# Scores of two heads issued together in two row groups, with PSUM banks handed out by the plan

### What does this kernel compute?

```python
def _L1_attn_ref(inputs, Wq, bq, Wk, bk, Wv, bv, Wo, bo):
    b = inputs.shape[0]
    q = _split_heads(inputs @ Wq + bq, b)      # (8, 8 heads, 256, 16)
    k = _split_heads(inputs @ Wk + bk, b)
    v = _split_heads(inputs @ Wv + bv, b)
    scores = jnp.einsum('bhqd,bhkd->bhqk', q, k) / jnp.sqrt(jnp.asarray(HEAD_DIM, dtype=jnp.float32))
    weights = jax.nn.softmax(scores, axis=-1)
    attn = jnp.einsum('bhqk,bhkd->bhqd', weights, v)
    concat = attn.transpose(0, 2, 1, 3).reshape(b, -1, EMBED_DIM)
    return concat @ Wo + bo

def reference(x, ...):
    x = _L0_conv_ref(x, ...)
    t = _to_tokens(x)
    t = t + _L1_attn_ref(_ln_t(t), ...)
    t = t + _L1_ffn_ref(_ln_t(t), ...)         # 8 experts, top 2
    return _from_tokens(t, x)
```

### What was edited?

S runs only for even units, and issues the matmuls of units u and u + 1 in turn: for each half of the queries one matmul on rows 0 to 63 and one on rows 64 to 127, each into the bank of its own unit, with one semaphore step for each unit. S stands in the plan as 0.55 us for two units, where it was 0.46 for each. The fixed banks are gone: while the plan is made, a stage of TensorE takes the bank (S takes two) that comes free first, out of all eight, and a list may hold as many as HOLDS says, S as many as two pairs of units. Waits for a bank go to the stage that held it, of whatever list. The leads that order the lists are other numbers.

```diff
--- before.py
+++ after.py
@@ -56,7 +56,10 @@
 
 SCORE, TURN, MIX = {}, {}, {}
 for _u in range(UNITS):
-    SCORE[f"S{_u}"] = (dict(pe=0.46, dve=0.59, act=0.9), [])
+
+
+    SCORE[f"S{_u}"] = ((dict(dve=0.59, act=0.9), [(f"S{_u - 1}", "pe")]) if _u % 2 else
+                       (dict(pe=0.55, dve=0.59, act=0.9), []))
     SCORE[f"R{_u}"] = (dict(dve=0.09, pool=1), [(f"S{_u}", "act")])
     TURN[f"T{_u}"] = (dict(pe=0.7, act=0.48), [(f"R{_u}", "pool")])
 for _k in range(GROUPS):
@@ -84,7 +87,8 @@
 KEEP_UP_TIME = 0.226
 P_BUFS = 4
 
-BANKS = dict(score=(0, 1), turn=(2,), mix=(3,), conv=(4, 5), pre=(6,), post=(7,))
+
+HOLDS = dict(score=2, turn=2, mix=1, conv=2, pre=2, post=1)
 
 
 TOPK = 2
@@ -114,8 +118,8 @@
 
 
 
-LEADS = dict(post=(-0.29, 0.06, -0.04, 3.33), weights=(0, 0, 0, -0.15), prepare=(-0.61, 0, 0, 0), mix=(-0.13, -0.18, 0.14, -0.07),
-             turn=(0.44, 0.1, 0.18, 0.35), score=(-0.08, 0.07, 0.08, 0.14), pre=(0.18, 0.06, 0.27, 0.06), conv=(0.64, 0.22, 0.13, 0.17))
+LEADS = dict(post=(0.585, 0.084, 0.11, 0.808), weights=(0.0, 0.0, 0.0, -0.885), prepare=(-1.659, 0.0, 0.0, 0.0), mix=(3.105, 0.68, 0.234, 0.2),
+             turn=(2.88, 0.769, 0.286, 0.362), score=(3.033, 0.689, 0.461, 0.355), pre=(3.191, 0.796, 0.68, 0.177), conv=(-0.39, 2.89, 3.123, 0.522))
 
 
 
@@ -135,20 +139,11 @@
 RINGS = {name: [(p, s) for p, s in in_order(name) if "pe" in stages[s][0]] for name, stages in LISTS.items()}
 
 
-def bank_number(name, n):
-
-    if name == "post" and RINGS[name][n][0] == NP - 1:
-        return (BANKS["post"] + BANKS["pre"])[n % 2]
-    return BANKS[name][n % len(BANKS[name])]
-
-
 def user_before(name, p, s):
 
     n = RINGS[name].index((p, s))
-    same = [k for k in range(n) if bank_number(name, k) == bank_number(name, n)]
-    if same:
-        return RINGS[name][same[-1]]
-    return None
+    held = 2 if name == "post" and p == NP - 1 else HOLDS[name]
+    return RINGS[name][n - held] if n >= held else None
 
 
 def list_of(s):
@@ -156,6 +151,12 @@
     kind = s.rstrip("0123456789")
     return {"S": "score", "R": "score", "T": "turn", "AV": "mix", "Wo": "mix"}.get(
         kind, "post" if s in POST else "conv" if s in LN1 else "pre")
+
+
+def reader(name, p, s):
+
+    kind = s.rstrip("0123456789")
+    return name, p, s, "dve" if kind in ("v", "gate", "mean", "bc") else list(LISTS[name][s][0])[-1]
 
 
 def plan():
@@ -188,7 +189,7 @@
                 last.append(("pre", p, "v", "dve"))
             if name == "pre" and s[0] in "qkv" and p >= 2:
 
-                last += [("score", p - 2, f"S{UNITS - 1}", "pe"), ("mix", p - 2, f"AV{GROUPS - 1}", "pe")]
+                last += [("score", p - 2, f"S{UNITS - 2}", "pe"), ("mix", p - 2, f"AV{GROUPS - 1}", "pe")]
             for engine, length in engines.items():
                 more = []
                 if engine == "pe":
@@ -196,7 +197,7 @@
                     user = user_before(name, p, s)
                     if user:
                         q, user = user
-                        more.append((name, q, user, list(stages[user][0])[-1]))
+                        more.append(reader(name, q, f"S{int(user[1:]) + 1}" if name == "score" else user))
                 g = UNITS * p + int(s[1:]) if name in ("score", "turn") else 0
                 if s[0] == "S" and name == "score" and engine == "act" and g >= P_BUFS:
                     more.append(("turn", (g - P_BUFS) // UNITS, f"T{(g - P_BUFS) % UNITS}", "pe"))
@@ -229,6 +230,8 @@
     for n in range(PREPARE):
         put("dve", "prepare", 0, f"Z{n}", 1.3, [("conv", 0, "normhi", "dve")])
     done, free_at, order = {}, {}, []
+
+    holder, banks, users = {}, {}, {}
     while any(queues.values()):
         best = None
         for (engine, name), queue in queues.items():
@@ -237,17 +240,30 @@
                 kept = KEEP_UP_TIME * KEEP_UP.get((key[1], key[2]), 0) * (engine == "pe")
                 begin = max([free_at.get(engine, 0) + kept]
                             + [done[x] + HOPS[x[3]] + SAME * (x[3] == engine) for x in needs])
+                taken = []
+                if engine == "pe":
+                    freed = sorted((done[holder[n][1]] + HOPS[holder[n][1][3]], n) if n in holder else (0, n)
+                                   for n in range(8) if n not in holder or holder[n][1] in done)
+                    taken = freed[:2 if name == "score" else 1]
+                    if len(taken) < (2 if name == "score" else 1):
+                        continue
+                    begin = max(begin, taken[-1][0])
                 rank = (begin - LEADS[name][key[1]], key[1])
                 if best is None or rank < best[0]:
-                    best = rank, engine, name, begin
-        _, engine, name, begin = best
+                    best = rank, engine, name, begin, [n for _, n in taken]
+        _, engine, name, begin, taken = best
         key, length, _ = queues[engine, name].pop(0)
         done[key] = free_at[engine] = begin + length
+        for k, n in enumerate(taken):
+            s = f"S{int(key[2][1:]) + k}" if name == "score" else key[2]
+            users[name, key[1], s] = holder[n][0] if n in holder else None
+            banks[name, key[1], s] = n
+            holder[n] = (name, key[1], s), reader(name, key[1], s)
         order.append((begin, engine, name, key[1], key[2]))
-    return sorted(order)
-
-
-PLAN = plan()
+    return sorted(order), banks, users
+
+
+PLAN, BANKS, USERS = plan()
 
 
 def build(nc, x, gn_w, gn_b, wq0, bq0, wk0, bk0, wv0, bv0, wp0, bp0,
@@ -436,16 +452,20 @@
         def bank_of(p, s, name=None):
 
             name = name or list_of(s)
-            return bank[bank_number(name, RINGS[name].index((p, s)))]
+            return bank[BANKS[name, p, s]]
 
         def stage_done(eng, p, s, name=None):
 
             name = name or list_of(s)
-            eng.wait_ge(ready_of[name], RINGS[name].index((p, s)) + 1)
+            if name == "score":
+                eng.wait_ge(score_ready, UNITS * p + int(s[1:]) + 1)
+            else:
+                eng.wait_ge(ready_of[name], RINGS[name].index((p, s)) + 1)
 
 
         gate_bank, lin_bank, ht_bank = bank[0:2], bank[2:4], bank[4:6]
         x_bank, y_bank = bank[6], bank[7]
+        slots_bank = next(b for n, b in enumerate(bank) if n not in (BANKS["post", NP - 1, "table"], BANKS["post", NP - 1, "xrows"]))
 
         def raw_of(e):
 
@@ -1175,7 +1195,7 @@
 
 
             dve.wait_ge(slots_turned, 1)
-            tlink(v.tensor_scalar(out_row[:], bank[3][:, 0:TILES], float(ROWS), None, ALU.add))
+            tlink(v.tensor_scalar(out_row[:], slots_bank[:, 0:TILES], float(ROWS), None, ALU.add))
             v.tensor_scalar(in_row[:], out_row[:], 1, None, ALU.logical_shift_right).then_inc(slots_ready, 1)
             for e in range(EARLY, E):
                 split(e)
@@ -1266,13 +1286,10 @@
 
             def free(name, p, s):
 
-                before_ = user_before(name, p, s)
-                if before_:
-                    q, user = before_
-                    sem_, per, value = (l0_read if name == "conv" and user in CONV else l1_read)(user)
+                if USERS[name, p, s]:
+                    held, q, user = USERS[name, p, s]
+                    sem_, per, value = (l0_read if held == "conv" and user in CONV else l1_read)(user)
                     pe.wait_ge(sem_, per * q + value)
-                elif bank_of(p, s, name) is bank[BANKS["pre"][0]] and name == "post":
-                    pe.wait_ge(l1_qk, 2 * HT * NP)
 
             def l0(p, s):
                 free("conv", p, s)
@@ -1356,13 +1373,20 @@
                         at = slice(t * 128, (t + 1) * 128)
                         i = mm3(o[:, at], ln_hi[:, at], ln_lo[:, at], wv_hi[:], wv_lo[:])
                 if s[0] == "S":
-                    b, hd = divmod(int(s[1:]), HEADS)
-                    t, rows = hd // 2, slice(hd % 2 * 64, hd % 2 * 64 + 64)
+                    u = int(s[1:])
+                    b, t = u // HEADS, u % HEADS // 2
+                    free("score", p, f"S{u + 1}")
                     pe.wait_ge(l1_qk, 2 * HT * p + 2 * t + 2)
                     for q in range(KT):
                         at = b * HW + q * 128
-                        i = m.matmul(o[:, q * HW:(q + 1) * HW], qk_st[p % 2][rows, 0, t, at:at + 128],
-                                     qk_st[p % 2][rows, 1, t, b * HW:(b + 1) * HW], start=True, stop=True)
+                        for k in range(2):
+                            rows = slice(64 * k, 64 * k + 64)
+                            i = m.matmul(bank_of(p, f"S{u + k}")[:, q * HW:(q + 1) * HW],
+                                         qk_st[p % 2][rows, 0, t, at:at + 128],
+                                         qk_st[p % 2][rows, 1, t, b * HW:(b + 1) * HW], start=True, stop=True)
+                            if q == KT - 1:
+                                i.then_inc(score_ready, 1)
+                    return
                 if s.startswith("AV"):
```

(5 more changed lines are left out.)

### What does the profiler show before the change?

The page is one execution under the profiler, slowest core; times in us unless marked ns, Lnnn a source line. Parts: engine busy times, 40 slices in busy tenths (PEclk is TensorE's granted clock), DMA queues, the critical chain, the costliest instruction groups (busy, mean ns, idle before and its releaser), DMA issues.

```text
span 424.9 us, 7449 instructions
## 1 busy us (share of the span) xinstructions
PE 366.4 (86%) x2252; PEld 265.6 (63%) x2277; DVE 306.7 (72%) x848; ACT 241.2 (57%) x631; POOL 211.9 (50%) x233
## 2 busy tenths in 40 slices
PE   6758779999999899999989768867999999999924
PEld 2344546676766665667656535334888988888812
DVE  3774557876766866887777982597888888888816
ACT  1133258798598778978777842502555454454404
POOL 5131335564475544466375370156477677776320
PEclk8688999999899999999999978879999999999965
DMA  5100000000000000000500357001111111110026
GB/s 132 27 3 2 0 0 2 1 2 2 0 2 0 2 1 27 2 1 2 149 26 1 100 150 223 25 0 37 30 49 43 38 46 40 46 41 23 18 78 220
DMA packets 19446, 16.89 MB, mean 40 GB/s; under 512 B 4778, under 2 KB 16306, under 8 KB 19408
## 3 DMA queue, kind: packets, MB, share of 16 engines
q1 hardware_dynamic: 16912, 12.21, 9.7%
q0 software_dynamic: 2496, 4.21, 3.3%
HBM read 12.66 MB, written 4.65 MB: 41 GB/s over the span
## 4 chain that ended last, share of the span: by engine, by line
PE 50%; DVE 26%; ACT 12%; issue 5%; DMA 3%; POOL 2%; SPq 0%; ACTq 0%; POOLq 0%; DVEq 0%
PE bank L1239 8%; PE bank L1240 6%; PE bank L1241 6%; PE bank L1462 6%; PE bank L1246 5%; ACT p L772 5%; PE bank L1453 4%; PE bank L1330 3%; DVE nmax L1054 3%; PE bank L1464 2%; DVE wf L1139 2%; PE bank L1364 2%; PE bank L1373 2%; ACT neg_hi L762 2%; ACT pt L782 2%
## 5 line engine op out<-in xcount | busy, mean ns | idle before, releaser
L664 POOL TENSOR_TENSOR p<-p,rinv 128x512 f32<-128x512 f32 x64 | 66.5, 1042 | 63.4 <-DVE rinv L1060 63.3
L1246 PE MATMUL bank<-idle_x 128*128 128x512 bf16 x229 | 77.4, 445 | 10.9 <-ACT pt L782 3.9
L772 ACT ACTIVATE p<-bank,nmax 128x256 f32<-128x256 f32 x128 | 60.2, 483 | 9.5 <-DVE nmax L1054 8.9
L1246 PEld LDWEIGHTS bank<-idle_x 128*128 128x128 bf16 x254 | 25.2, 111 | 49.5 <-issue 18.9
L681 POOL DMA_INDIRECT ys_dram<-diag,out_row x39 | 39.5, 1013 | 29.9 <-PE bank L1419 19.4
L674 POOL DMA_INDIRECT ln<-xs_dram,in_row x39 | 41.0, 1051 | 18.0 <-issue 11.3
L833 ACT ACTIVATE p<-bank 128x512 f32<-128x512 f32 x39 | 23.3, 599 | 42.0 <-PE bank L1241 42.0
L782 ACT COPY pt<-bank 128x512 f32<-128x512 f32 x64 | 38.2, 597 | 10.3 <-PE bank L1330 9.9
L1054 DVE TENSOR_REDUCE nmax<-bank 128x2 f32<-128x512 f32 x64 | 43.0, 672 | 0.8 <-PE bank L1364 0.8
L1330 PE MATMUL bank<-ident,p 128*128 128x128 f32 x256 | 39.2, 276 | 2.7 <-issue 1.4
L1193 DVE SCALAR_TENSOR_TENSOR p<-p,bank 128x512 f32<-128x512 f32 x39 | 26.8, 688 | 19.7 <-ACT p L833 19.6
(11 more groups left out here) (270 smaller groups left out, 951.9 us busy)
## 6 DMA issues: line engine op xcount, KB each, us to landing
pt<-ys_dram SPq DMA_DIRECT2D x4, 512.0 KB, 5.4
stream<-in_x SPq DMA_DIRECT2D x4, 256.0 KB, 3.4
xs_dram<-w_raw SPq DMA_DIRECT2D x4, 256.0 KB, 2.6
p<-in_L_ffn_W SPq DMA_DIRECT2D x4, 256.0 KB, 4.7
pt<-in_L_ffn_W SPq DMA_DIRECT2D x4, 256.0 KB, 3.9
out<-stream SPq DMA_DIRECT2D x4, 256.0 KB, 2.2
xc<-in_L_ffn_W SPq DMA_DIRECT2D x3, 256.0 KB, 2.7
sq<-in_L_ffn_V SPq DMA_DIRECT2D x3, 256.0 KB, 3.1
```

The costliest lines, as they stand in the source:

```text
L664: g.tensor_tensor(out=p1[:, u % P_BUFS], in0=p1[:, u % P_BUFS], op=ALU.mult, in1=rinv1[:, u, :].unsqueeze(2).to_broadcast([128, KT, HW])). ...
L772: a.activation(p1[:, u % P_BUFS, q], sc[:, q], ACT.Exp, bias=nmax1[:, u, q:q + 1], accum_out=sum1[:, u, q:q + 1]).then_inc(l1_exp, 1)
L1246: m.matmul(o[:], idle_x[:, 0:128], idle_x[:], start=True, stop=True)
```

### How long did it take before?

| | us |
|---|---|
| median of 3 runs | 426.61 (426.51 to 428.63) |
| the profiled execution, its own time | 426.69 |
| its span in the profile | 424.9 |
| TensorE matmul busy in the span | 366.4 (86%) |
| VectorE busy | 306.7 (72%) |
| ScalarE busy | 241.2 (57%) |
| GpSimd busy | 211.9 (50%) |

### Faster or slower?

New time over old: 0.9562, so faster.

The kernel takes 407.94 us (median of 4 runs, 406.96 to 409.5) against 426.56 us of before beside it; the ratio is 0.9562, 95% interval 0.951 to 0.9615.

A forecast was written before the change was run, and what follows sets the result against it. TensorE was taken to bound the attention stretch. About 7 us from the overlapping scores and 0.5 for the banks gave 426.6 - 7.5 = 419.1, stated as 419.0 us, range 411.5 to 425.5.

The forecast's parts named there:

- 0.55 us for the scores of two heads: Score matmuls in attention: overlapping row groups take two heads from 0.92 to 0.55 us, saving 12 us of TensorE over 32 pairs.
- 60% of 12 us: Share of the saved TensorE time expected to reach the kernel's end, about 7 us.
- TensorE sets the pace: Attention stretch: TensorE busy 46.6, 47.5 and 47.2 us of three 50 us windows, ScalarE about 41, VectorE 36 to 38.
- 0.5 us for the banks: Gain from banks given by the plan, against waits of 3.9 us behind the turned scores' copy and 0.8 behind exponentials.
- The rival: Attention: row groups do not overlap, bursts add some 0.06 us of ScalarE-chain waits per 64 heads; ends at 430; slower 0.09.

### Why was the prediction right in direction and wrong in size?

The main cause of the 18.6 us is the handing out of the PSUM banks, with the order of stages that it permits, and not the overlap of the scores. With single scores, free banks and a new order the kernel took 413.45 us against 426.99, that is 13.5 us; with the pairs alone, on fixed banks and with their own new order, it took 422.48 us, that is 4.5 us. The two sum to 18.0.

**That the pair overlaps, and what it costs.** The prediction took 0.55 us for the scores of two heads in place of 0.92, 12 us of TensorE. Measured are 0.44 to 0.50 us. By the busy time of the score matmuls, 30.5 us before and 15.8 after, it is 14.7 us, so the saving was sized a little low. About half of it is the overlap: with both heads of a pair on rows 0 to 63, and all else as in the changed kernel, the score matmuls were busy for 23.2 us. The other half comes with issuing four matmuls in one block. The Trainium skill, "TensorE: Matmul & The Clock Gate", section "Why this matters for your kernels", says that matmuls of small contraction that lie in distinct row groups run concurrently. The traces agree: with both heads on rows 0 to 63 the block takes 0.67 us, on two row groups 0.44.

**What of it reaches the end.** The prediction counted 60% of 12 us, 7 us. The pairs were worth 4.5 us on fixed banks (2.9 to 7.8 by the interval) and 5.5 us on free ones (413.45 to 407.94), so 7 was somewhat high, though not beyond the noise. In the profiles the stretch from the first score to the last projection (the end of the attention) became 7.4 us shorter between single scores and pairs on free banks, each with leads of its own (186.8 to 179.4), and the routing to experts behind it 2.1 us longer (32.0 to 34.1). The overlap by itself is less: with both heads of a pair on the same rows the time was 409.58 us, 1.6 us more for 7.4 us more of matmuls. The reason given, that TensorE sets the pace because it is busy 47 of 50 us, was too simple: where TensorE shed matmuls, a part of them turned into waits for other engines. In the kernel with pairs on fixed banks it was busy ten microseconds less between 60 and 210 us, but up to 262 us it waited 6.0 us for the copy of the turned scores and 5.0 for the exponentials, where the kernel before had 3.9 and 0.8 up to 260 us.

**What the banks are worth. Here the prediction failed.** It read 3.9 and 0.8 us of waits for a bank in the trace of the kernel before and put 0.5 us for the banks into its sum of 7.5; measured are 7.2 us with the old order and 13.5 with a new one. For these waits alone 0.5 was about right: with every engine in its old order and only the banks handed out freely, the first score came 0.7 us earlier, and the stretch from there to the last projection was 0.6 us shorter. But that kernel took 419.76 us in all, 7.2 us less, and 5.2 us of it lie behind the last projection. Three things were missed.

- The waits for a bank were read up to 260 us only. The costliest one stood behind it, in the routing of the last pair of images, where VectorE and TensorE take turns. There 13 idle matmuls, which only keep the clock up, went to the bank that the next stage would use, the rank matmuls. ScalarE read it until 267.45, so the idle ones ran from 267.5 on and the rank matmuls began at 272.04, while their input was ready at 268.54. It cost 3.5 us. With the banks free the idle matmuls run from 262.2 on, in the gap for which they were meant. A second wait of this kind, 0.61 us at 258.76, goes as well.
- The idle matmuls that waited also failed at their purpose. TensorE sat idle for 2.18 us, and the 13 matmuls then took 4.67 us at a granted clock of 0.66 in that window, so in part at the lower of its two levels, 1.2 GHz; with the bank free they took 2.96 us at 1.00, all at 2.4 GHz. These 1.7 us are about half of the 3.5. A further 1.2 us behind the last projection also go with a higher clock, but that the banks caused it is not shown.
- The bank is also a constraint on the order. With one bank for the turned scores and one for the projections of queries, keys and values, the plan could not place such a stage before the last one of its kind was read out. With all eight banks open and new leads the first score came 5.3 us earlier than in the old order (62.6 to 57.3), the stretch from the first score to the last projection took 186.8 us in place of 188.5, and the routing behind it 32.0 in place of 33.3. New leads alone do not do this: with pairs and new leads on fixed banks the first score came at 62.2 us only.

The Trainium skill, "Perfetto Trace Analysis", section "Matmul Optimizations", advises that all eight PSUM banks be used so that instructions can proceed side by side. This case agrees in direction: all eight were in use before as well, each tied to one list, and handing them out by who is done first gave 7.2 us with no instruction moved.

**The rival.** The strongest case against a gain had the row groups not overlapping, and bursts of scores adding waits of ScalarE, some 4 us, to end at 430 us. The first did not come: the overlap is there. The second did: ScalarE waited 13.6 us for the maxima in the changed kernel, where it was 8.9. No loss from it shows at the end, and its waits for the turned scores fell from 9.9 to 3.6 us, and those for the projections of queries and keys from 10.5 to 4.3 (55 to 255 us).

**What stays open.** How much of the 6.3 us between old and new order on free banks (419.76 to 413.45) is the leads' alone was not measured; fixed banks with single scores and new leads were not tried. That the pairs with new leads on fixed banks gained 4.5 us in all, and came only 1.1 us earlier to their first score (63.3 to 62.2), speaks against a large part, but there a pair also had to wait for both of its banks. The leads found for the experiments may be further from their best than those of the changed kernel; then 13.5 and 4.5 would be rather too small than too large. The pairs gained 5.5 us on free banks, of which the overlap returns 1.6, within the noise; how the rest divides between the joined block and the other leads is open.

### What carries over to other kernels?

Before pricing a cheaper stage on a nearly full engine, list what that engine waits for in every stage, to the end of the kernel, and ask which waits are for a buffer and not for data. Here a PSUM bank tied to a list of stages cost twice: as waits, and as orders that the plan could not choose. So try giving banks out by who is done first. Idle matmuls that keep the clock up want a target that is free when the gap begins; here, without it, they started when the gap was nearly over, delayed the real work and ran partly at the lower clock.

### What did the runs show of the hardware?

- Two row groups of 64 rows run side by side: four matmuls of 256 columns take 0.44 us as a block, and 0.67 us when all four use rows 0 to 63. Two matmuls of one head took 0.42 to 0.50 us. From 0.42 and 0.67 I estimate that a block of scores costs about 0.17 us beyond its matmuls in this kernel ((0.67 - 0.42) / 2 is 0.125 us for each further matmul, 0.42 less two of those is 0.17), which joining blocks would save too.
- Two heads' single blocks that stand next to each other overlap already in part: with single scores on free banks four matmuls, a block of each row group, took 0.52 us. Over the whole of that kernel the score matmuls were busy for 26.7 us, where it was 30.5.

```profile
147.54 0.60 PE L1377 MATMUL bank<-wf 64*128 64x256 f32 x4 [0.80 <-DVE wf L1059]
148.06 1.07 PE L1386 MATMUL bank<-pt,v_pad 128*32 128x256 f32 x16
```

- The granted clock stood at 0.50 between 252 and 257 us of the kernel before, although TensorE was busy all of the 5 us. Ahead of it, from 246 to 250 us, TensorE was busy 1.90 of 4 us. The changed kernel had as sparse a stretch at the same stage, 1.80 of the 4 us from 232 to 236 us, and its clock stayed at 1.00 there and from 236 to 241 us. Why the two differ is not shown.
